# Keys and values of a second attention, projected during the first expert layer and kept on chip

### What is the reference?

```python
k = (cond @ wk.T + bk).reshape(B, L, H, D).transpose(0, 2, 1, 3)
v = (cond @ wv.T + bv).reshape(B, L, H, D).transpose(0, 2, 1, 3)
scores = jnp.einsum('bhnd,bhld->bhnl', q, k) * inv_sqrt_d + mask[:, None]
attn = jax.nn.softmax(scores, axis=-1)
o = jnp.einsum('bhnl,bhld->bhnd', attn, v)
...
x = x + jnp.tanh(g_xattn[0]) * _L0_xattn_ref(_layernorm(x), ctx, ...)
x = x + jnp.tanh(g_ffn[0]) * _L0_ffn_ref(_layernorm(x), ...)      # 16 experts, 2 per token
x = x + jnp.tanh(g_xattn[1]) * _L1_xattn_ref(_layernorm(x), ctx, ...)
x = x + jnp.tanh(g_ffn[1]) * _L1_ffn_ref(_layernorm(x), ...)      # 16 experts, 4 per token
```

### What does the change do?

A class `KeysAndValues` holds the keys and padded values of all 16 batches in SBUF. The whole context, 2 MB, is loaded by `attention0` behind its own loads and ahead of its moves. Batches 0 to 9 are projected in the first `route`, 10 to 15 around the first `run_tiles`; ScalarE moves them out of PSUM. The bias of the values is added on TensorE by a matmul with one row. `attention1` loses `project_kv`, `bias_kv`, the load of the context and the clearing of its padded values.

```diff
 # attention0, SyncE, after the weights of attention1
+            sp.dma_start(keep.ctxT[:], a["ctxT"].rearrange("b (k p) t -> p b k t", p=P)).then_inc(keep.weights_loaded, 16)
...
+class KeysAndValues:
+    def __init__(self, nc, m):
+        self.nc = nc
+        self.kT = m.sb("kT", [P, NB, D // P, P])
+        self.vpad = m.sb("vpad", [P, NB, H1, 32])
+        self.cleared, self.projected, self.moved = m.sems("kv_cleared kv_projected kv_moved")
+    def clear(self):
+        self.nc.gpsimd.memset(self.vpad[:].rearrange("p b h d -> p (b h d)"), 0.0).then_inc(self.cleared, 1)
+    def project(self, pe, keep, j, bank, after=None):
+        nc, KT = self.nc, D // P
+        if after is not None:
+            pe.wait_ge(self.moved, after + 1)
+        for o in range(KT):
+            for k in range(KT):
+                nc.tensor.matmul(bank[:, o * P:o * P + P], keep.wkT[:, k, o * P:o * P + P], keep.ctxT[:, j, k, :],
+                                 start=(k == 0), stop=(k == KT - 1))
+        for k in range(KT):
+            nc.tensor.matmul(bank[:, D:2 * D], keep.ctxT[:, j, k, :], keep.wvT[:, k, :], start=(k == 0), stop=False)
+        nc.tensor.matmul(bank[:, D:2 * D], keep.ones[0:1, :], keep.bvb[0:1, :], start=False, stop=True).then_inc(self.projected, 1)
+    def move(self, act, keep, j, bank):
+        nc = self.nc
+        act.wait_ge(self.projected, j + 1)
+        for k in range(D // P):
+            nc.scalar.activation(self.kT[:, j, k, :], bank[:, k * P:k * P + P], ACT.Identity, bias=keep.bk[:, k:k + 1])
+        whole = self.vpad[:, j]
+        dst = bass.AP(whole.tensor, whole.offset, [list(whole.ap[0]), [64, 8], [32 + HD1, 2], [1, HD1]])
+        act.wait_ge(self.cleared, 1)
+        nc.scalar.activation(dst, bank[:, D:2 * D].rearrange("p (m e d) -> p m e d", m=8, e=2), ACT.Copy)\
+            .then_inc(self.moved, 1)
...
 # attention1
-                sp.dma_start(ctxT[:, b.u], a["ctxT"][b.j].rearrange("(k p) t -> p k t", p=P)).then_inc(ctx_loaded[b.u], 16)
-            nc.gpsimd.memset(vpad[:].rearrange("p u h d -> p (u h d)"), 0.0).then_inc(padded, 1)
-                pool.wait_ge(k_biased, b.after(1, 1))
-            def bias_kv(b):
...
-                bias_kv(b)
-                    bias_kv(n4)
-            def project_kv(b):
...
-                project_kv(b)
-                    project_kv(n4)
...
 # route, GpSimd: after the layer norm and the numbers
             pool.wait_ge(numbered, 1)
+            if kv:
+                kv.clear()
             for b in range(NB):
 # route, ScalarE
+            if kv:
+                kv.move(act, keep, 0, psKV[0])
+                kv.move(act, keep, 1, psKV[1])
             for b in range(NB):
                 act.wait_ge(x_T, b + 1)
...
                 nc.scalar.activation(xT[:, b % 2], psT[b % 2][:], ACT.Copy).then_inc(xT_ready, 1)
+            if kv:
+                kv.move(act, keep, 2, psKV[0])
             act.wait_ge(shifted_ready, 1)
             nc.scalar.activation(ex[:], shifted[:], ACT.Exp).then_inc(ex_ready, 1)
+            if kv:
+                for j in range(3, 7):
+                    kv.move(act, keep, j, psKV[j % 2])
...
+                if kv and b in (7, 11, 15):
+                    j = 7 + (b - 7) // 4
+                    kv.move(act, keep, j, psKV[j % 2])
 # route, TensorE
-            pe.wait_ge(router_loaded, 32 if cfg.biased else 16)
...
-            stay_awake(14)
+            if kv:
+                kv.project(pe, keep, 0, psKV[0])
+                kv.project(pe, keep, 1, psKV[1])
+            else:
+                stay_awake(14)
...
+            if kv:
+                kv.project(pe, keep, 2, psKV[0], after=0)
+                kv.project(pe, keep, 3, psKV[1], after=1)
             pe.wait_ge(chosen_ready, 1)
...
             last.then_inc(counted, 1)
+            if kv:
+                for j in range(4, 7):
+                    kv.project(pe, keep, j, psKV[j % 2], after=j - 2)
...
                 last.then_inc(marks_used, 1)
+                if kv and b in (3, 7, 11):
+                    j = 7 + (b - 3) // 4
+                    kv.project(pe, keep, j, psKV[j % 2], after=j - 2)
 # run_tiles: batches 10 and 11 ahead of the tiles, 12 and 13 behind them, 14 and 15 ahead of the joining
+                keep.kv.move(act, keep, 10, banks[2])
+                keep.kv.move(act, keep, 11, banks[3])
...
+                keep.kv.move(act, keep, 12, banks[0])
+                keep.kv.move(act, keep, 13, banks[1])
...
+                keep.kv.move(act, keep, 14, banks[0])
+                keep.kv.move(act, keep, 15, banks[1])
             joined.scale_last(act)
...
+                keep.kv.project(pe, keep, 10, banks[2])
+                keep.kv.project(pe, keep, 11, banks[3])
             pe.wait_ge(cfg.weights_loaded, cfg.loads)
...
+                pe.wait_ge(h_ready, FREE + NT)
+                keep.kv.project(pe, keep, 12, banks[0])
+                keep.kv.project(pe, keep, 13, banks[1])
+                pe.wait_ge(keep.kv.moved, 14)
                 pe.wait_ge(qw_ready, 1)
...
+                pe.wait_ge(swb_ready, 1)
+                keep.kv.project(pe, keep, 14, banks[0])
+                keep.kv.project(pe, keep, 15, banks[1])
```

More of the change, by code:

```diff
@@ L368, in _ @@
             batch_by_batch(step)
-            sp.wait_ge(keep.weights_loaded, 128)
+            sp.wait_ge(keep.weights_loaded, 144)
         @block.gpsimd
@@ L792, in _ @@
             batch_by_batch(step)
+class KeysAndValues:
+    IN_ROUTE, IN_TILES = 10, 2
+    def __init__(self, nc, m):
[26 more added lines that the diff above has]
+            .then_inc(self.moved, 1)
 def attention1(nc, a, keep):
@@ L806, in attention1 @@
         qwT, swb, gbo = keep.qwT, keep.swb, keep.gbo
-        wkT, wvT, bqb, bvb, bk = keep.wkT, keep.wvT, keep.bqb, keep.bvb, keep.bk
+        bqb, kT, vpad = keep.bqb, keep.kv.kT, keep.kv.vpad
         headmask = m.sb("headmask", [P, 8])
-        ctxT = m.sb("ctxT", [P, U, KT, P])
         maskb = m.sb("maskb", [P, U, P])
@@ L813, in attention1 @@
         qT = m.sb("qT", [P, 2, KT, P])
-        kT = m.sb("kT", [P, KT, P])
         quarter = m.sb("quarter", [P, 4])
         kexp = m.sb("kexp", [P, 2, KT, 4, P])
-        vpad = m.sb("vpad", [P, U, H1, 32])
         den = m.sb("den", [P, 2, H1])
@@ L835, in attention1 @@
         psTQ = m.psum("psTQ", [P, 512])
-        psKV = m.psum("psKV", [P, 2, D])
         def halves(bank, first, dt=F32):
@@ L845, in attention1 @@
         s_stats, s_mv, s_veps, s_rstd, s_xn, s_const, s_shift = m.sems("stats mv veps rstd xn const shift")
-        ctx_loaded, mask_loaded = ([m.sem(f"{n}{u}") for u in range(U)] for n in ("ctx_loaded", "mask_loaded"))
+        mask_loaded = [m.sem(f"mask_loaded{u}") for u in range(U)]
         x_step, qx_ready, padded, padded2 = m.sems("x_step qx_ready padded padded2")
@@ L849, in attention1 @@
             "t_done xt_ready q_proj q_scaled q_biased qT_done qT_ready")
-        kv_proj, k_biased, v_ready, k_spread = m.sems("kv_proj k_biased v_ready k_spread")
+        k_spread = m.sem("k_spread")
         scored, masked, exp_done = m.sems("scored masked exp_done")
@@ L884, in _ @@
             nc.gpsimd.memset(headmask[:], 1.0).then_inc(padded, 1)
-            nc.gpsimd.memset(vpad[:].rearrange("p u h d -> p (u h d)"), 0.0).then_inc(padded, 1)
-            pool.wait_ge(padded, 2)
+            pool.wait_ge(padded, 1)
             nc.gpsimd.affine_select(out=headmask[:], in_=headmask[:], compare_op=ALU.is_ge, fill=0.0, base=0,
                                     pattern=[[-HD1, 8]], channel_multiplier=1).then_inc(padded, 1)
-            pool.wait_ge(padded, 3)
+            pool.wait_ge(padded, 2)
             nc.gpsimd.affine_select(out=headmask[:], in_=headmask[:], compare_op=ALU.is_ge, fill=0.0, base=HD1 - 1,
@@ L902, in spread @@
                 for k in range(KT):
-                    last = nc.gpsimd.tensor_tensor(kexp[:, v, k], kT[:, k:k + 1, :].broadcast_to([P, 4, P]),
+                    last = nc.gpsimd.tensor_tensor(kexp[:, v, k], kT[:, b.j, k:k + 1, :].broadcast_to([P, 4, P]),
                                                    quarter[:].unsqueeze(2).broadcast_to([P, 4, P]), ALU.mult)
@@ L1031, in _ @@
             quantise_x(0)
-            dve.wait_ge(padded, 3)
             def scale_q(b):
@@ L1147, in _ @@
             pe.wait_ge(qx_ready, 1)
-            pe.wait_ge(padded, 3)
             def transpose_inputs(b):
@@ L1205, in weigh_values @@
                 if o == 0:
-                    pe.wait_ge(v_ready, b.after(1, 1))
                     if not known_first(b, 1):
@@ L1212, in weigh_values @@
                         h = 8 * o + 2 * i + e
-                        last = nc.tensor.matmul(psN[32 * i:32 * i + 32, o, :], vpad[:, b.u, h, :], ET[:, h, :],
+                        last = nc.tensor.matmul(psN[32 * i:32 * i + 32, o, :], vpad[:, b.j, h, :], ET[:, h, :],
                                                 start=(o == 0 and e == 0), stop=(e == 1), skip_group_check=True)
```

(30 more changed lines are left out.)

### What does the profiler show before the change?

The page is one execution under the profiler, slowest core; times in us unless marked ns, Lnnn a source line. Parts: engine busy times, 40 slices in busy tenths (PEclk is TensorE's granted clock), DMA queues, the critical chain, the costliest instruction groups (busy, mean ns, idle before and its releaser), DMA issues. The chain is left out here.

```text
span 1094.7 us, 20943 instructions
## 1 busy us (share of the span) xinstructions
PE 781.3 (71%) x6206; PEld 522.2 (48%) x6207; DVE 752.2 (69%) x2444; ACT 559.4 (51%) x1471; POOL 481.7 (44%) x591
## 2 busy tenths in 40 slices
PE   2698888888862866730578887756339999999950
PEld 1233333333251655520235454435228999999940
DVE  7988888887169212257747777735977888888868
ACT  2046666667522433334368888842126565566522
POOL 5634444430022777753203232212245666667634
PEclk9769999999785899985779999978559999999985
DMA  7857777651043333352000000004922222222339
GB/s 247 180 113 158 136 144 132 131 118 18 1 165 87 96 103 102 102 156 85 7 16 23 16 17 15 2 1 155 419 72 68 89 88 91 91 86 91 90 121 306
DMA packets 107032, 113.26 MB, mean 103 GB/s; under 512 B 10704, under 2 KB 97632, under 8 KB 106208
## 3 DMA queue, kind: packets, MB, share of 16 engines
q1 hardware_dynamic: 91056, 76.46, 26.0%
q0 software_dynamic: 12288, 33.57, 10.0%
q10 hardware_dynamic: 3616, 2.36, 0.9%
HBM read 76.12 MB, written 36.24 MB: 103 GB/s over the span
## 5 line engine op out<-in xcount | busy, mean ns | idle before, releaser
L495 ACT ACTIVATE a_E<-a_psB 128x512 f32<-128x512 f32 x256 | 145.6, 597 | 87.7 <-PE a_psB L685 76.0
L550 DVE TENSOR_REDUCE a_nm<-a_psA 128x2 f32<-128x512 f32 x256 | 165.7, 686 | 30.1 <-PE a_psA L655 29.1
L1884 PE MATMUL L_t_psG<-L_t_xT,L_t_wtile 128*128 128x128 f32 x1280 | 159.4, 278 | 1.7 <-ACT L_t_xT L1674 1.7
L1884 PEld LDWEIGHTS L_t_psG<-L_t_xT,L_t_wtile 128*128 128x128 f32 x1280 | 153.9, 193 | 12.6 <-issue 10.6
L1644 POOL DMA_INDIRECT L_results<-L_t_y,L_target x128 | 127.2, 994 | 72.3 <-DVE L_t_y L1813 51.5
L1638 POOL DMA_INDIRECT L_t_x<-L_normed,L_source x128 | 124.4, 972 | 58.0 <-PE L_t_psX L1872 27.8
L685 PE MATMUL a_psB<-a_qstk,a_kstk 60*128 60x256 bf16 x512 | 95.1, 284 | 19.1 <-ACT a_E L495 17.1
L655 PE MATMUL a_psA<-a_kstk,a_qstk 60*128 60x256 bf16 x512 | 99.7, 294 | 3.4 <-DMA a_kstk<-a_stack 2.3
L961 ACT ACTIVATE a_E<-a_S,a_nmax 128x128 f32<-128x128 f32 x256 | 98.7, 391 | 0.0
L1701 ACT ACTIVATE L_t_wtile<-L_wup 128x1024 f32 x80 | 83.5, 1045 | 22.0 <-issue 12.7
L701 PE MATMUL a_psND<-a_E,a_vpad 128*32 128x256 f32 x1024 | 85.9, 410 | 9.8 <-issue 9.2
(11 more groups left out here) (247 smaller groups left out, 1697.2 us busy)
## 6 DMA issues: line engine op xcount, KB each, us to landing
L_t_rows<-L_results SPq DMA_DIRECT2D x24, 512.0 KB, 4.8
a_stack<-a_hi SPq DMA_DIRECT2D x32, 192.0 KB, 2.6
a_qstk<-a_stack SPq DMA_DIRECT2D x32, 192.0 KB
a_kstk<-a_stack SPq DMA_DIRECT2D x32, 192.0 KB
a_stack<-a_mid SPq DMA_DIRECT2D x32, 128.0 KB, 2.6
L_normed<-L_r_xn SPq DMA_DIRECT2D x2, 2048.0 KB, 8.5
L_wdown<-in_L_down SPq DMA_DIRECT2D x1, 4096.0 KB, 35.0
L_wup<-in_L_up SPq DMA_DIRECT2D x1, 3072.0 KB, 17.2
```

The source lines that it names most:

```text
L495: nc.scalar.activation(E[:, c % 8], psB[c % 2][:], ACT.Exp, scale=SCALE0).then_inc(b_exp, 1)
L550: nc.vector.tensor_reduce(nm[:, v, tt, 4 * k + e:4 * k + e + 3:2], score_bank(b, c)[:], AX.X, ALU.max, negate=True).then_inc(a_max, 1)
L1884: last = nc.tensor.matmul(psG[b.u][:, f * P:f * P + P], wtile[:, b.u % 2, k, f * P:f * P + P], xT[:, b.u % 2, k, :], start=(k == 0), stop= ...
```

### How long did it take before?

| what | value |
| --- | --- |
| median of three runs | 1092.7 us |
| profiled execution | 1096.41 us, its span 1094.7 us |
| busy in the span | PE 781.3, DVE 752.2, ACT 559.4, POOL 481.7 us |
| data moved in the first of the 40 slices (27.4 us) | 247 GB/s |
| 340 to 360 us (end of the first routing) | PE busy 6.27 of 20 us, granted clock 0.50 |
| 640 to 660 us (steps of `attention1`) | PE busy 16.34, ACT 16.64, DVE 14.24 of 20 us, granted clock 1.00 |
| one step of `attention1` | 11.07 us (scores read by DVE at 670.43 and next at 681.50) |

### What was expected?

The second attention's steps were taken as bound by a loop through ScalarE, TensorE and VectorE, with projections beside it. The terms 14 + 2 + 4 + 6 + 4 - 8 gave +22 us, or 1115 us, with 1099 to 1130 at 8 in 10.

### What happened to the run time?

The edit cost 3.1% of the run time.

The kernel took 1127.68 us with the change (median of four runs, 1127.03 to 1129.73) against 1091.78 us before. The ratio is 1.0314, with a 95% interval of 1.0266 to 1.0363, so the change made it slower by some 36 us, inside the range that was forecast. A run that took over 1.5% more than the fastest of its kernel counts as slow, and the ratios and their intervals leave it out; medians and ranges are over all runs.

The account below looks back on a forecast made before the run.

Parts of the forecast that it names:

- The wait: First routing: ScalarE's first two moves wait for GpSimd's clearing, so its copies begin near 323.5 us, 14 us late.
- the cost of the cooled clock: First routing: 2 us are added to the late copies because TensorE has cooled.
- The steps of the second attention: Second attention: nothing expected from the twelve steps of 11.07 us, as projection and biases stand beside the loop.
- 0.76 us of idling of TensorE behind VectorE: Second attention's steps: TensorE was read as idling 0.76 us behind VectorE after the projection.
- The load of the context: First attention: 2 MB loaded ahead of its first moves take 8 us at 247 GB/s, of which 4 were counted.
- three projections between TensorE's marks: Marking loop: three projections of 3.8 us each between TensorE's marks, with four buffers of lead, cost 4 us.
- The tiles and the joining: Projections around the tiles and ScalarE's moves ahead of the joining cost 6 us more.
- The prologue of the second attention: Before the second attention's steps: a gain of 8 us over four batches, two of them overlapped by other work.
- The case that the prediction made against itself: Steps shrink by 1 us twelve times and the routing hides half of its delay; time near 1090 us.

### Why was the prediction right in its sign and range, and where it was wrong?

**The main cause is the order of ScalarE's list in the first routing.** The change put the moves of the first two batches of keys and values ahead of ScalarE's copies of the transposed batches. The second half of a move waits until GpSimd has cleared the padded values, which ended at 321.6 us, and the copies that the routing needs began 13.3 us later in it than before. TensorE idled for 13.84 us in the meantime, its clock fell, and the scoring ran at 0.50 to its end, which cost another 11.8 us, and the ranking behind it 2.9 us. Together these are 28 of the 33.3 us between the two profiled spans. With these two moves put behind the copies and nothing else changed, the logits came 21.6 us into the routing instead of 46.1 (21.0 before), and the kernel took 1106.06 us (median of ten runs from 1097.75 to 1130.38) instead of 1127.68.

**The wait was forecast well.** The prediction read 14 us from the end of GpSimd's numbers and from the clearing of 2048 columns in 1.81 us, scaled to 7.2 us for 8192. The clearing took 7.04 us and the delay was 13.3.

**The step that failed is the cost of the cooled clock.** The prediction took "2 us because TensorE has cooled", as if the clock came back within a few batches; no row stood behind that figure. It did not come back in 25 us. With TensorE kept busy through the wait by 58 matmuls whose result nobody reads, the copies began just as late, but the scoring ran at a granted clock of 1.00 in steps of 0.83 us, the logits came at 336.2 us instead of 348.0, the first mark came 13.25 us behind them instead of 16.2, and the kernel took 1118.77 us. The term is 11.8 us in the scoring and 2.9 in the ranking, 14.7 together. The Trainium skill ("TensorE: Matmul & The Clock Gate", section "What's actually happening") says that the low clock is the default and that activity releases it; the trace here agrees for the wait, but shows that an engine counted as busy for 24.82 of 25.0 us with transposes and small matmuls stayed at 1.2 GHz.

**The steps of the second attention lost 4.7 us where nothing was forecast.** The prediction expected nothing there, because the projections stand beside the loop. That much was right: the undisturbed steps still take 11.06 us. But the projections had kept the clock up. The prediction read 0.76 us of idling of TensorE behind VectorE; that was the wait of the weight loads, while the matmuls had no gap there. Without the projections they have one of 1.09 to 1.10 us in the steps that were read, those of 11.06 us too, so the gap alone does not make a step longer. But the granted clock over 630 to 670 us was 0.91 instead of 1.00, and four intervals of the fifteen took 12.1 to 12.4 us. With six matmuls per step in their place, whose result nobody reads, the eleven full steps took 11.05 to 11.07 us.

**The load of the context showed no cost of its own.** For the 2 MB loaded ahead of the first attention's moves the prediction counted 4 us. The first scores of the first attention did start at 44.1 us instead of 40.2, yet the first routing began at 301.9 us against 302.2. Between 250 and 300 us the granted clock was 0.86 before and 1.00 after; that this gave the delay back was not tested. In the three other profiled kernels with the same load the routing began at 299.8, 301.7 and 312.4 us, the last at a granted clock of 0.75 in that stretch, so the start moves by more than the 4 us in question.

**The smaller terms.** For three projections between TensorE's marks the prediction counted 4 us. The marking loop took 16.4 us instead of 15.3, at a granted clock of 1.00 instead of 0.50. The same loop took 17.3 us at 0.90 with the 58 added matmuls, and 19.9 us at 0.74 with the two moves put behind the copies, so it cost between 1.2 and 4.6 us in these runs, and more at the lower clocks; what kept the clock up in it is not shown. The tiles and the joining lost 6.6 us, where 6 was forecast. The prologue of the second attention gained 5.2 us and not 8. In it four operations that quantise `x` took 3.23 us together instead of 1.14, while GpSimd was spreading keys that it now has from the start. The second routing, which the prediction left out, gained 3.3 us; there the change moved TensorE's wait for the router's weights behind its first work. The terms from the tiles on are read from the two traces and were not tested one by one.

**That the time fell inside the range is in part luck.** The forecast was 22 us and the two spans differ by 33.3. The terms that came out dearer (the clock, the steps, the prologue and smaller ones) add up to some 22 us, and those that came out cheaper (the load, the marking loop, the second routing and a little of the wait) took back 11 of them. The case that the prediction made against itself, twelve steps shorter by 1 us each and half of the routing's delay hidden, has a slip: 12 us and half of 16 us off the forecast make 1094.7 us, not 1090. Neither happened: the steps did not shrink, and the routing hid nothing of its delay.

### What carries over to other kernels?

Work that is moved into an idle stretch has to stand behind what the path needs next in every in-order list that it enters, and its slowest precondition (here a clearing on a third engine) has to be followed into each of them. Before matmuls are taken out of a stage, read what the granted clock owes to them: work that sits beside the path can be what keeps the clock up on it. A wait of TensorE should be priced with the stage behind it at half clock as the upper bound: here the scoring stayed there to its end (11.8 us), where a short ramp of 2 us had been assumed.

### What was not expected of the hardware?

A scoring loop of the same instructions per batch held either of two clocks to its end: entered at 1.00 it ran in 0.83 us per batch at 1.00, entered after 13.84 us of idling it ran in 1.60 us per batch at 0.50, and the profile calls TensorE busy in both (13.89 of 14.2 us and 24.82 of 25.0 us).

GpSimd's clearing held one operation of VectorE for its whole length. This is the normalising of the last eight of the 16 batches in the trace of the kernel after, by line; after the colon stand the shortest, median and longest duration in ns:

```profile
L115 DVE TENSOR_SCALAR L_r_xn<-x,L_r_mv,L_r_rstd x8: 405/406/7090, 312.2 to 314.6; 128x256 f32<-128x256 f32 x8
```

One of the eight took 7090 ns where the median is 406, beside the clearing of 7.04 us. The Trainium skill ("SBUF — State Buffer", section "Who interferes with whom") says that VectorE in its two-port modes and GpSimd share one pair of ports, that the first to issue holds it for the whole instruction and that the other blocks fully; the trace agrees, with 7.09 us against 0.41, though it does not show in which mode the operation ran. It did not set the routing's time here: with the two moves put behind the copies the same hold was still there (9.53 us for eight operations) and cost the scoring one short wait of TensorE (0.64 us).
